# The part up to the first layer as an unrolled pipeline of units with a share for GpSimd

**Profile.** One profiled execution on the slowest core, in us unless ns is written; L12 is line 12 of the kernel. 1 busy time (PEld: TensorE's weight loads), 2 busy tenths in 40 slices (PEclk: granted clock), 3 DMA queues, 4 the chain that ended last, 5 costly groups with the idle time before them and its releaser, 6 DMA issues.

```text
span 3145.3 us, 107880 instructions
## 1 busy us (share of the span) xinstructions
PE 2860.8 (91%) x38740; PEld 2322.3 (74%) x38740; DVE 2675.6 (85%) x4866; ACT 2344.3 (75%) x4275; POOL 2302.0 (73%) x2158
## 2 busy tenths in 40 slices
PE   4655999998999999999999999999999999999998
PEld 4544777777777777777777777777777777777776
DVE  2577988898988988888988889888889888889885
ACT  2335778787788787787787787787887787877885
POOL 0006888787787887887888877888878888878873
PEclk9867999999999999999999999999999999999999
DMA  4000000000000000000000000000000000000000
GB/s 131 1 0 21 2 1 0 0 0 13 25 1 0 0 0 13 25 1 0 0 0 13 25 1 0 0 0 12 26 1 0 0 0 2 16 1 0 0 0 27
DMA packets 16830, 28.30 MB, mean 9 GB/s; under 512 B 6256, under 2 KB 11376, under 8 KB 15856
## 3 DMA queue, kind: packets, MB, share of 16 engines
q1 hardware_dynamic: 16624, 25.57, 2.5%
HBM read 23.47 MB, written 2.10 MB: 8 GB/s over the span
## 4 chain that ended last, share of the span: by engine, by line
PE 72%; ACT 12%; issue 9%; DVE 5%; POOL 1%; SPq 1%; ACTq 1%; DMA 0%; DVEq 0%; POOLq 0%
PE o L629 9%; PE s L585 6%; PE s L598 5%; PE p L556 4%; PE p L568 4%; PE o L671 4%; PE o L616 3%; ACT vt L887 3%; PE p L557 3%; PE p L558 3%; PE o L568 3%; PE s L568 3%; PE p L658 3%; PE o L658 2%; ACT oT L926 2%
## 5 line engine op out<-in xcount | busy, mean ns | idle before, releaser
L356 POOL TENSOR_TENSOR arena<-arena 128x512 f32<-128x512 f32 x768 | 967.8, 1280 | 42.1 <-DVE arena L1250 20.2
L365 POOL TENSOR_TENSOR arena<-arena,rinv 128x512 f32<-128x512 f32 x768 | 778.1, 1044 | 189.6 <-DVE rinv L1276 171.7
L374 POOL TENSOR_TENSOR es<-es,sinv 128x1024 f32<-128x1024 f32 x192 | 365.3, 1903 | 289.9 <-DVE sinv L1317 289.9
L1237 DVE TENSOR_REDUCE ss<-sq 128x8 f32<-128x512 f32 x768 | 504.2, 678 | 1.4 <-ACT sq L878 1.4
L556 PE MATMUL p<-w_hi,xs_hi 128*128 128x512 f32 x576 | 283.5, 492 | 118.6 <-ACT vt L887 82.9
L1247 DVE TENSOR_TENSOR arena<-p,tabs 128x512 f32<-128x512 f32 x288 | 197.1, 684 | 210.4 <-ACT sq L878 210.4
L629 PE MATMUL o<-oT,wo_s 128*128 128x256 f32 x1536 | 347.1, 379 | 0.0
L878 ACT ACTIVATE sq<-p 128x512 f32<-128x512 f32 x288 | 177.1, 615 | 199.3 <-PE p L558 198.6
L629 PEld LDWEIGHTS o<-oT,wo_s 128*128 128x128 f32 x1536 | 291.3, 190 | 43.2
L906 ACT ACTIVATE es<-es 128x1024 f32<-128x1024 f32 x192 | 202.5, 1055 | 97.8 <-DVE es L1300 97.6
L1291 DVE TENSOR_REDUCE smax<-s 128x16 f32<-128x1024 f32 x192 | 235.0, 1224 | 18.7 <-PE s L585 18.5
(11 more groups left out here) (227 smaller groups left out, 7649.1 us busy)
## 6 DMA issues: line engine op xcount, KB each, us to landing
w_raw<-in_wqkv SPq DMA_DIRECT2D x6, 1536.0 KB, 7.6
wo_s<-in_wo SPq DMA_DIRECT2D x6, 512.0 KB, 3.5
out_x<-xtok SPq DMA_DIRECT2D x8, 256.0 KB, 3.0
w_raw<-in_w SPq DMA_DIRECT2D x6, 341.0 KB, 3.9
w_s<-in_w SPq DMA_DIRECT2D x6, 192.0 KB, 2.4
vt<-in_w SPq DMA_DIRECT2D x2, 341.0 KB, 9.7
pT<-in_w SPq DMA_DIRECT2D x2, 341.0 KB, 9.9
es<-in_w SPq DMA_DIRECT2D x1, 341.0 KB, 9.5
```

The lines of the kernel that those rows point to most:

```text
L356: gps.tensor_tensor(ad[:, c, :], cr[:, c, :], ur[:, c, :], ALU.add).then_inc(add_done, 1)
L365: gps.tensor_tensor(g3(ad[:, c, :], DH), g3(ad[:, c, :], DH), bc(rinv[:, 8 * c:8 * c + 8], DH), ALU.mult).then_inc(rv_done, 1)
L374: gps.tensor_tensor(g3(es[:, a, :], S), g3(es[:, a, :], S), bc(sinv[:, a, :], S), ALU.mult).then_inc(pn_ready, 1)
L1237: v.tensor_reduce(ss[:, 8 * c:8 * c + 8], g3(sq[:, u, :], DH), AX_X, ALU.add).then_inc(ss_red, 1)
```

**Old kernel.**

- time, median of 3 runs: 3148.46 us (3148.36 to 3152.44)
- profiled execution: 3147.05 us, its span 3145.3 us
- PE busy: 2860.8 us (91%)
- DVE busy: 2675.6 us (85%)
- ACT busy: 2344.3 us (75%)
- POOL busy: 2302.0 us (73%)

**Computes.**

```python
# x, ctx: (64, 64, 128) f32; 4 heads of 32
q = layernorm(x); k = v = ctx
ig = concat(q, k, v) @ igate_kernel + igate_bias       # (64, 64, 4)
fg = concat(q, k, v) @ fgate_kernel + fgate_bias
cs = cumsum(log_sigmoid(fg))                           # over the 64 steps, for each head
log_D = where(lower_triangle, cs_i - cs_j, -inf) + ig_j
max_log_D = max_j(log_D); D = exp(log_D - max_log_D)
C = (qh @ kh.T / sqrt(32)) * D
normalizer = maximum(abs(sum_j(C)), exp(-max_log_D))
h = (C / (normalizer + 1e-6)) @ vh
x = x + per_head_norm(h) * outnorm_scale
y = layernorm(x)
for i in range(6):                                     # on y, added to x at the end
    y = y + local_attention(shift(y), Wqkv[i], ...) @ Wo[i]
    y = y + gated_ffn(shift(y), W1[i], W2[i], ...)
x = x + y
```

**Change tried.** The loads of x and context come in five pieces with a semaphore each, and the small loads are ordered behind the first piece. The loops are unrolled in the program, with two or three buffers for what a unit hands on. Context is transposed straight from its loaded place; the transposed operands are kept for each unit, where they were copied to a staging buffer. The causal mask is added by a product into the accumulator instead of an operation on VectorE. The norm of each head no longer subtracts a mean from the mixed values, since the values are centred before by GpSimd, and the size of the normaliser enters the variance as one more column of the sum. GpSimd takes the centring of the values, the output scale, the residual and two operations of the second norm. The bias products move from behind unit 0's first transposes to the end, and the split of layer 0's weights goes into the mixing stage. In the layers' steps the three differences of weight chunks 3 to 5 are placed earlier on GpSimd's queue.

The diff, cut to its core (in the last part only the new lines are shown):

```diff
@@ -269,27 +300,27 @@
         def _(sp):
             xv = x.rearrange("(p t) d -> t p d", t=TOK)
             cv = ctx_in.rearrange("(p t) d -> t p d", t=TOK)
-            for k in range(2):
-                sl = slice(k * 2048, (k + 1) * 2048)
-                sp.dma_start(g3(xtok[:, sl], D), xv[:, k * 16:(k + 1) * 16, :]).then_inc(ld_x, 16)
-                sp.dma_start(g3(ctok[:, sl], D), cv[:, k * 16:(k + 1) * 16, :]).then_inc(ld_ctx, 16)
-            sp.dma_start(wg[:], wgate.rearrange("(k p) g -> p k g", p=128)).then_inc(ld_small, 16)
-            sp.dma_start(bg[:], bgate.partition_broadcast(128)).then_inc(ld_small, 16)
+            for k, (first, end) in enumerate(PIECES):
+                sl = slice(first * 512, end * 512)
+                sp.dma_start(g3(xtok[:, sl], D), xv[:, 4 * first:4 * end, :]).then_inc(ld_x[k], 16)
+                sp.dma_start(g3(ctok[:, sl], D), cv[:, 4 * first:4 * end, :]).then_inc(ld_ctx[k], 16)
+                if k == 0:
+                    sp.dma_start(wg[:], wgate.rearrange("(k p) g -> p k g", p=128)).then_inc(ld_gate, 16)
+                    sp.dma_start(bg[:], bgate.partition_broadcast(128)).then_inc(ld_gate, 16)
             sp.dma_start(onorm[:], outnorm.partition_broadcast(128)).then_inc(ld_small, 16)
             sp.dma_start(causal[:], causal_c).then_inc(ld_small, 16)
-            sp.dma_start(rot_base[:], rot_c).then_inc(ld_small, 16)
-            sp.dma_start(band_f[:], band_c).then_inc(ld_small, 16)
-            sp.dma_start(vecs_all[:], vec).then_inc(ld_small, 16)
-
+            sp.dma_start(w_raw[:], wqkv[0]).then_inc(ld_wqkv, 16)
+            sp.dma_start(rot_base[:], rot_c).then_inc(ld_tab, 16)
+            sp.dma_start(band_f[:], band_c).then_inc(ld_tab, 16)
             for k, src in enumerate((qscale, kscale)):
                 rep = src.partition_broadcast(128)
-                sp.dma_start(scales[:, :, 2 * k, :], rep).then_inc(ld_small, 16)
-                sp.dma_start(scales[:, :, 2 * k + 1, 0:32], rep[:, :, 32:64]).then_inc(ld_small, 16)
-                sp.dma_start(scales[:, :, 2 * k + 1, 32:64], rep[:, :, 0:32]).then_inc(ld_small, 16)
-            sp.dma_start(w_raw[:], wqkv[0]).then_inc(ld_wqkv, 16)
-            sp.dma_start(wo_s[:], wo[0]).then_inc(ld_wo, 16)
+                sp.dma_start(scales[:, :, 2 * k, :], rep).then_inc(ld_tab, 16)
+                sp.dma_start(scales[:, :, 2 * k + 1, 0:32], rep[:, :, 32:64]).then_inc(ld_tab, 16)
+                sp.dma_start(scales[:, :, 2 * k + 1, 32:64], rep[:, :, 0:32]).then_inc(ld_tab, 16)
+            sp.dma_start(vecs_all[:], vec).then_inc(ld_vec, 16)
             for layer in range(DEPTH):
                 sp.dma_start(w1_all[layer], w1[layer]).then_inc(ld_bias, 16)
+            sp.dma_start(wo_s[:], wo[0]).then_inc(ld_wo, 16)
             sp.dma_start(w1_raw[:], w1[0]).then_inc(ld_w1, 16)
             sp.dma_start(w2_s[:], w2[0]).then_inc(ld_w2, 16)
...
+            def centre_values(u):
+
+                pool.wait_ge(c_meaned, u + 1)
+                gps.tensor_tensor(vst[:, 16 * u:16 * u + 16, 0:XD], g3(ctok[:, tiles(u)], XD), bc(c_mean[u % 2], XD),
+                                  ALU.subtract).then_inc(c_centred, 1)
+
+            def output_scale(u):
+
+                if not unit(u):
+                    return
+                pool.wait_ge(h_normed, u + 1)
+                pool.wait_ge(ld_small, 32)
+                gps.tensor_tensor(g3(hmix[u % 2], D), g3(hmix[u % 2], D), mid(onorm[:], 4), ALU.mult).then_inc(h_scaled, 1)
+
+            def first_residual(u):
+
+                if not unit(u):
+                    return
+                pool.wait_ge(h_scaled, u + 1)
+                gps.tensor_tensor(xtok[:, tiles(u)], xtok[:, tiles(u)], hmix[u % 2], ALU.add).then_inc(x1_made, 1)
+
+            def centre_x1(u):
+
+                if not unit(u):
+                    return
+                pool.wait_ge(y_meaned, u + 1)
+                since(pool, x1_mm, u - 1)
+                gps.tensor_tensor(g3(centred[u % 2], D), g3(xtok[:, tiles(u)], D), bc(y_mean[u % 2], D),
+                                  ALU.subtract).then_inc(y_centred, 1)
+
+            def normalise_x1(u):
+
+                if not unit(u):
+                    return
+                pool.wait_ge(y_rated, u + 1)
+                gps.tensor_tensor(g3(centred[u % 2], D), g3(centred[u % 2], D), bc(y_var[u % 2], D),
+                                  ALU.mult).then_inc(y_normed, 1)
...
             def step(k, q, L):
 
                 stationary_lo(k - 1, 0, local(q, 1))
+                split_lo_at(q, 2, L, 3)
                 scale_qk(k - 2, 0, 0)
                 scale_qk(k - 2, 0, 1)
+                split_lo_at(q, 2, L, 4)
                 scale_qk(k - 2, 0, 2)
                 scale_qk(k - 2, 0, 3)
                 scale_qk(k - 2, 1, 0)
                 scale_qk(k - 2, 1, 1)
                 scale_qk(k - 2, 1, 2)
                 stationary_lo(k - 1, 1, local(q, 1))
+                split_lo_at(q, 2, L, 5)
                 rotary_sum(k - 2, 1, 3)
-                split_lo_at(q, 2, L, 3)
                 scale_qk(k - 2, 1, 3)
-                split_lo_at(q, 2, L, 4)
-                split_lo_at(q, 2, L, 5)
                 rotary_sum(k - 1, 0, 0)
...
+            for u in range(UNITS):
+                centre_values(u)
+            for i in range(UNITS + 2):
+                output_scale(i - 1)
+                first_residual(i - 1)
+                normalise_x1(i - 2)
+                centre_x1(i - 1)
+                if i < 6:
+                    split_lo(0, i)
...
+            def weight_rows(u):
+
+                if not unit(u):
+                    return
+                if u == 0:
+                    pe.wait_ge(causal_ready, 1)
+                    pe.wait_ge(scan_step, 10)
+                    pe.wait_ge(xt_kept, UNITS)
+                since(pe, g_added, u)
+                since(pe, x1_kept, u - 4)
+                for h in range(2):
+                    mm(TP[h][:, :], twin[HALVES[h], :], causal_b[HALVES[h], :], start=True, stop=True)
+                for c in range(8):
+                    for k in range(2):
                         for b in range(2):
-                            c = k * XH + h
-                            o = (k % 2) * 256 + h * 64
-                            last = mm(TP[k // 2][HALVES[b], o:o + 64], st_sel[:, c:c + 1].broadcast_to([128, 64]),
-                                      gro[:, 5, 64 * b:64 * b + 64], start=True, stop=True)
-                last.then_inc(first_step, 1)
-                if not first:
-                    pe.wait_ge(x1_kept, u - 1)
-
+                            r, o = 64 * k + 8 * u + c, c * 64
+                            last = mm(TP[k][HALVES[b], o:o + 64], ident[HALVES[k], r:r + 1].broadcast_to([64, 64]),
+                                      gro[HALVES[k], 5, 64 * b:64 * b + 64], start=False, stop=True, skip_group_check=True)
+                last.then_inc(rows_mm, 1)
...
             def mixed_values(u):
 
-                pe.wait_ge(first_step, ASTEPS * u + ASTEPS)
-                pe.wait_ge(staged, u + 1)
-                carry_wait()
+                if not unit(u):
+                    return
+                if u == 0:
+                    pe.wait_ge(a_kept, 1)
+                    pe.wait_ge(em_kept, 1)
+                pe.wait_ge(c_centred, u + 1)
+                pe.wait_ge(weighted, u + 1)
+                since(pe, h_normed, u)
+                since(pe, h_squared, u)
+                for c in range(16):
+                    for b in range(2):
+                        o = (c % 8) * 33
+                        last = mm(OT[c // 8][HALVES[b], o:o + 33], gexp[u % 3][HALVES[b], c * 64:(c + 1) * 64],
+                                  vst[HALVES[b], 16 * u + c, :], start=True, stop=True)
+                last.then_inc(mixed_mm, 1)
...
+            pe.wait_ge(const_made, 7)
+            for u in range(UNITS + 2):
+                if unit(u):
+                    context_transposes(u)
+                if unit(u - 1):
+                    norm_transposes(u - 1)
+                if unit(u - 2):
+                    gate_products(u - 2)
+
+            pe.wait_ge(scan_step, 4)
+            nc.tensor.transpose(OT[0][:, 0:128], gpk[:, 3, :], ident[:])
+            nc.tensor.transpose(OT[0][:, 128:256], gpk[:, 0, :], ident[:]).then_inc(scan_step, 1)
+
+            pe.wait_ge(scan_step, 8)
+            nc.tensor.transpose(OT[1][:, 0:128], gro[:, 3, :], ident[:]).then_inc(a_mm, 1)
+            weight_rows(0)
+            nc.tensor.transpose(OT[0][:, 0:128], gro[:, 6, :], ident[:]).then_inc(em_mm, 1)
+            mixing_scores(0)
+            weight_rows(1)
+            for i in range(UNITS):
+                weight_rows(i + 2)
+                mixed_values(i)
+                x1_transposes(i - 2)
+                mixing_scores(i + 1)
+            pe.wait_ge(ld_bias, 16 * DEPTH)
+            pe.wait_ge(ld_vec, 16)
+            bias_products(range(0, 4))
```

(262 more changed lines are left out.)

373 lines of the change are left out of this document (125 added, 248 removed).

**Effect.** The edit saved 4.2% of the run time.

The changed kernel takes 3015.23 us (median of 4 runs, 3015.06 to 3017.75) against 3148.53 us before; the ratio is 0.9576, with a 95% interval of 0.9559 to 0.9592. The spans of the two profiled executions are 3013.5 and 3145.3 us: 131.8 us less. The forecast was 3075 us with a range of 3052 to 3098, so the direction was right and the gain, 133 us instead of 73, was nearly twice the forecast.

A forecast was written before the change was run, and what follows sets the result against it. Chains of short operations were taken to bound the kernel up to the first layer; earlier start, shorter first stage and mixing units bring the first layer product from 263.6 to near 190 us, 73 us less: 3075 us, 3052 to 3098.

The forecast's parts named there:

- The chain as the limit: Up to the first layer: chains of short operations, not an engine, bound the kernel; TensorE busy 71.4 of 143 us.
- the early start: Start of the kernel: unit 0 starts when the first pieces of x and context land, near 6 us, not 30.6.
- the direction: Whole kernel: the change makes it faster, chance 0.97, against 0.01 same and 0.02 slower.
- The last steps: After the last mixing, near 169 us: residual and second norm 12 us, then 8 us to the first layer product, near 190.
- The first stage and the scan: Normalisation stage: TensorE sets the pace with 54 us, ending near 64 us; then the scan's chain, 11 us.
- the filling of the pipeline: Between scan and mixing: filling the next pipeline takes 10 us, so the mixing begins near 85 us.
- The mixing unit: Mixing stage: near 10.5 us in series for a unit instead of 18; eight units 84 us, ending near 169 us.
- the one from the normaliser to the next value products: Within a mixing unit: normaliser through scores together some 6 us, and about 1 us of handovers.
- The value products: Within a mixing unit: TensorE's value products stay in series, 3.6 us for a unit.
- The layer boundaries: Five layer boundaries: the weight differences moved on GpSimd act only there; nothing taken for them.
- The sum: Up to the first layer product: all terms together put it near 190 us instead of 263.6, 73 us less.
- The rival that was named: Moved differences delay GpSimd's scaling 15 us at each of five boundaries, units stay at 18 us: 3180 us; slower 0.02.

**Why the prediction was wrong in size.**

**The main cause of the gain.** Of the 131.8 us that the span fell, 56.0 us come from the mixing stage, where a unit went from 16.6 to 8.3 us. The cause there is a pair: the second half of each unit (head norm, residual, second norm) is issued one or two units behind its first half (the lag), and VectorE has 5.2 us of work for a unit where it had 12.65. The kernel before and three kernels of the new form give the four corners:

| us for a mixing unit | VectorE 12.65 to 13.2 us of work | VectorE 5.2 to 5.4 us of work |
|---|---|---|
| second half right behind the first | 16.58 (kernel before) | 14.73 |
| second half with its lag | 13.99 | 8.32 (changed kernel) |

With the same operations in the changed kernel but the lag taken away, the kernel took 3059.1 instead of 3015.2 us. With the lag kept but VectorE loaded about as before (GpSimd's operations back on it and unused work added), it took 3055.3 us, and without the added work 3022.6. Against the kernel before, less work without the lag gains 1.9 us for a unit and the lag without less work 2.6 us; together they gain 8.3. Without the lag the chain of round trips between four engines sets the time, so less work on VectorE hardly shows; with VectorE full, hiding the round trips only brings the time down to VectorE's work.

The other three corners differ from each other only in the order and in what VectorE has to do. The kernel before also differs from them in its loops, its single set of staging buffers and its operations, so the steps from it, 1.9 and 2.6 us, are of the order of size only; what the second buffers, the unrolling and the mask by a product are worth by themselves was not measured. In the corner without the lag, the operations that VectorE gave away stand on the chain as GpSimd's, 4.6 us for a unit, which may be one reason why so little is gained there; no run tested it.

**What was right.** The chain as the limit, the early start, the direction. The prediction let unit 0 start near 6 us instead of 30.6; it starts at 6.31, and with this start alone taken back the kernel took 3039.2 us (3037.0 and 3041.5), 24 us more. The last steps, from the end of the last unit's mixing to the first layer product, were set at 21 us and took 17.4 (132.67 to 150.10), a small miss.

**The first stage and the scan, over-priced by 17 us.** The prediction set TensorE's work in the first stage at 54 us, by adding the busy times of two groups of gate products and two sets of transposes. These groups overlap on the engine: a gate product lasts 0.57 us in the record, but the next one begins 0.43 us after it, and a unit takes 5.28 us from context transposes to context transposes (24.56 to 29.84 us), so 42 us for eight. The stage ended at 54.6 instead of 64 us. The scan and the filling of the pipeline were given 21 us and took 13.7 to the first value product (68.26 us).

**The mixing unit, over-priced by 2 us.** It was set at 10.5 us, from the durations of the kernel before in series. A unit took 8.3, and the eight units to the end of the last head norm took 64.4 instead of 84 us (68.26 to 132.67). The list of what stays in series was right: in the unit from 79.23 to 87.82 us the normaliser, squares, sum, logarithm and exponential end at 81.98, the head norm and scores at 84.06, and the value products end the unit. The term that was too large is the one from the normaliser to the next value products: 7 us with the handovers were set, 4.9 were taken (79.23 to 84.16). The value products were set at 3.6 us and took 3.62 in five of the seven units, but in two units they ran at the upper clock level, in 2.06 us; those two units took 7.2 us, the others 8.6 to 9.2.

**The layer boundaries, priced at nothing: the step that failed in kind.** The prediction took nothing for the three weight differences moved on GpSimd, and named as the other side that they would hold up the scalings behind them by 15 us at each boundary. They are worth 18.3 us between the two traces, and the kernel before with only this order changed took 3127.9 us, with a span 19.4 us shorter. The product of a weight chunk waited for its difference, which waited in GpSimd's queue behind seven scalings: the step at the boundary to layer 1 was 31.1 us against 21.5 of an ordinary one, and 23.1 us with the order alone changed. The excess stands in the trace of the kernel before, where the term could have been priced; the prediction gave no reason for its nothing but that there are only five boundaries.

**The sum.** 190 us for the first layer product against 150.1: 16.7 us from the first stage and the scan, 19.6 from the mixing units, 3.6 from the end of it. With 18.3 us from the boundaries, and the 1.5 us by which the times fell more than the spans, that is the 60 us by which 3075 missed 3015. The rival that was named (units staying at 18 us, boundaries 15 us longer) did not come about in either part. Its 18 us for a unit, 143/8, were read from a stretch that runs on past the last unit's mixing; the units of the kernel before took 16.6.

**What is open.** The 26.4 us gained within the first stage are read from the two traces only: 16.4 us of them are the bias products with the wait for their load (TensorE's transposes of unit 0 end at 37.09 us, its gate products begin at 53.45), and the rest the transposes and products of neighbouring units with hardly a wait between. No run took these apart. What the bias products now cost at the end is also read from the trace alone:

```profile
138.90 1.09 PE L616 MATMUL t<-ident,vt 128*128 128x128 f32 x4
```

```profile
140.03 0.58 ACT L980 COPY xT<-t 128x512 f32<-128x512 f32 x1 [3.72 <-PE t L616]
140.51 0.63 ACT L964 ACTIVATE sq<-vt 128x512 f32<-128x512 f32 x1
```

Unit 6's transposes had their operand at 136.35 us but came behind the first bias products, at 138.90. ScalarE's copy of them waited 3.72 us, and its square for unit 7 stands behind that copy in its queue, though the square's operand was ready at 137.53. The last transposes then begin at 144.21 us, with their operand ready at 143.55. By an estimate from these times the bias products hold up the end by some 3 us, 2.4 in the first place and 0.7 in the second, about as much as the 2.8 us by which the stretch from unit 7's normaliser to the last copy of the normed x1 grew.

**What to carry to other kernels.**

A loop over units whose time is a chain through several engines is shortened by issuing the far half of a unit behind the near half of the next, and by taking work from the busiest engine; each alone may show little, as here (some 2 to 3 us of 16.6), so price them together by the larger of the chain that is left and the fullest engine. In a pipeline of repeated steps, compare the odd step (a layer's first) with an ordinary one before anything else: its excess is where an order of queues can be worth something. Here the order on GpSimd gave back 8.0 of the 9.6 us of excess at layer 1, and about half of the 40 us over the five boundaries. Busy times of groups that overlap on TensorE are not to be added; take the distance from start to start.

**What was not expected of the hardware.**

TensorE's granted clock fell from 1.00 to 0.50 at about 75 us in the changed kernel, in a wait of 2.70 us without a product, which ended at 75.57 us, and stayed at 0.50 for most of the rest of the mixing stage (0.60 on the mean over 79.23 to 129.12), though TensorE was busy for 39.94 of its 49.89 us. What that cost depended on the products. The 64 value products of a unit took 2.06 us at 1.00 and 3.62 us at 0.50, while 24 bias products (one column each behind a load of 128 x 128 f32 weights) took the same at both levels. Windows over exactly these stretches, TensorE alone, of after (value products of units 0, 2 and 5, then 24 bias products) and of before (24 bias products); the columns are start:end, length, busy us (instructions), granted clock, DMA share and GB/s:

```profile
68.26:70.32 2.06, 2.06 (x78) 1.00 0.03 8
84.16:87.78 3.62, 3.62 (x65) 0.50 0.02 5
109.12:111.18 2.06, 2.06 (x64) 1.00 0.03 8
132.06:136.60 4.54, 4.54 (x25) 0.50 0.00 0
```

```profile
46.62:51.17 4.55, 4.55 (x25) 1.00 0.00 0
```

So the lower level adds 1.6 us to a unit's value products, which stand on its chain: the unit that ends with the value products at 109.12 took 7.16 us (104.16 to 111.32), where a unit with the lower level ahead of it and in it took 8.6 (79.23 to 87.82). Not all of it is kept: each of the two short units was followed by one of 9.2 us, so a pair took 16.3 us instead of 17.2, and 0.9 us was gained.
